# First image's agents: strided row sums on GpSimd, a weight product begun ahead of the pools, and a new order of TensorE's setup work

## The edit

GpSimd now sums the rows of channel tiles 0 and 1 for all seven regions and of tiles 2 and 3 for the even regions, with one strided operation over all regions of a parity, and VectorE only those of tiles 2 and 3 for the odd regions. TensorE starts quarter 0 (two of its four matmuls) ahead of the mix, does quarter 1 ahead of the pointwise product and that ahead of the bias column, and leaves half of quarter 2 and all of quarter 3 behind the fold. The agents turn in bank 7 and the bias column lies in bank 4. VectorE's filter products move behind the pointwise copy, and ScalarE's copies of quarters 2 and 3 behind the fold's copies.

```diff
+            for ts, firsts in (((0, 1), range(2)), ((2, 3), range(1))):
+                for t in ts:
+                    pool.wait_ge(x_loaded[t], 16)
+                next_rows(slice(ts[0], ts[-1] + 1), firsts)
-            for t in range(CT):
-                pool.wait_ge(x_loaded[t], 16)
-                if t % 2:
-                    for i in POOL_REGIONS:
-                        region_rows(i, slice(t - 1, t + 1))
...
             agent_back(act, 0, 1)
-            p1_copy(2)
-            p1_copy(3)
             turn_agents(0)
             load((w_vT[:], wvT, v_load), (w_projT[:], projT, proj_load))
             x_split(0, 0)
             x_split(0, 1)
-
-            load((w2_in, w2T, w2_load))
             for g in range(8):
                 g_copy(0, g)
+            p1_copy(2)
+            p1_copy(3)
+            load((w2_in, w2T, w2_load))
...
-                if t == 1:
-                    for i in mine:
-                        pool_rows(i, slice(0, 2))
...
-            dve.wait_ge(pe_setup, B1_MADE)
-            dve.tensor_tensor(b1p[:], psum[:, 6, 0:CT], par[:, 6, :], ALU.add).then_inc(v_b1, 1)
             pwo_copy(0, 5, first=True)
+            # the six filter products stand here, and no longer ahead of the taps
...
+            dve.wait_ge(pe_setup, B1_MADE)
+            dve.tensor_tensor(b1p[:], psum[:, 4, 0:CT], par[:, 6, :], ALU.add).then_inc(v_b1, 1)
...
+            pe.wait_ge(p1_load, 32)
+            proj_w1(0, range(0, 2))
             mix(0, 7)
             spread_taps()
-            pe.wait_ge(p1_load, 32)
-            proj_w1(0)
+            proj_w1(0, range(2, CT))
+            proj_w1(1)
+            pointwise(0, 5)
             pe.wait_ge(par_ready, 1)
+            pe.wait_ge(gs_read[0], 1)
             for m in range(CT):
                 for k in range(CT):
-                    ins = mm(psum[:, 6, m:m + 1], p1_in[:, k, P * m:P * m + P], par[:, 7, k:k + 1], k == 0, k == CT - 1)
+                    ins = mm(psum[:, 4, m:m + 1], p1_in[:, k, P * m:P * m + P], par[:, 7, k:k + 1], k == 0, k == CT - 1)
             ins.then_inc(pe_setup, 1)
-            proj_w1(1)
-            pointwise(0, 5)
-            pe.wait_ge(v_b1, 1)
             pe.wait_ge(v_op, 1)
...
-            proj_w1(2)
-            proj_w1(3)
-
-            pe.wait_ge(w_p1_ready, 2)
+            proj_w1(2, range(0, 2))
             turn_agents(0)
...
             def first_prior(g):
 
+                if g == 0:
+                    pe.wait_ge(v_b1, 1)
...
             for g in range(8):
                 fold_agents(0, g, first_prior)
-            pe.wait_ge(w_p1_ready, CT)
+            proj_w1(2, range(2, CT))
+            proj_w1(3)
+            pe.wait_ge(w_p1_ready, 2)
             pe.wait_ge(v_bias, 1)
```

More of the change, by code:

```diff
@@ L161 @@
 TAPS_AROUND = (0, 1, 2, 3, 5, 6, 7, 8)
-POOL_REGIONS = (0, 2, 4, 6)
+ROWS_FIRST = 3
 POOL_XT = (3, 5, 7)
@@ L763, in agent_relu, with next_rows @@
                 pool.tensor_scalar(c3, c3, 0.0, None, ALU.max).then_inc(conv_ready, 1)
-            def next_rows(ts):
+            def next_rows(ts, firsts=range(2)):
                 plane = xin[:, ts].rearrange("p t (h w) -> p t h w", h=H)
-                for first in range(2):
+                for first in firsts:
                     step = WIN[first + 2][0] - WIN[first][0]
@@ L921, in turn_agents @@
                 act.wait_ge(at_turned, i + 1)
-                copy(at_bd, psum[:, 1 if i == 0 else 5, 0:AGS].rearrange("p (t a) -> p t a", a=PAIR), SCALE).then_inc(at_ready, 1)
+                copy(at_bd, psum[:, 7 if i == 0 else 5, 0:AGS].rearrange("p (t a) -> p t a", a=PAIR), SCALE).then_inc(at_ready, 1)
             def g_copy(i, g):
@@ L1274, in g_rest @@
                     .then_inc(g_low, 1)
-            mine = [i for i in range(POOL) if i not in POOL_REGIONS]
+            mine = range(1, POOL, 2)
             for t in range(CT):
@@ L1302, in next_sum @@
                         dve.wait_ge(chain, rows_added[0])
-                        dve.wait_ge(rows_ready, 2 * len(POOL_REGIONS))
+                        dve.wait_ge(rows_ready, ROWS_FIRST)
                     ins = pool_cols(k - len(mine))
@@ L1348, in product @@
                     col_of.rearrange("p (o s) -> p o s", o=1).broadcast_to([n, 2 * rows, 2 * cols_]), ALU.mult, ALU.mult)
[L1350 to L1355, removed]
             dve.wait_ge(mix_loaded, 16)
@@ L1374, in _ @@
                 dve.tensor_scalar(c3, c3, 0.0, None, ALU.max).then_inc(made, 1)
-            dve.wait_ge(pe_setup, B1_MADE)
-            dve.tensor_tensor(b1p[:], psum[:, 6, 0:CT], par[:, 6, :], ALU.add).then_inc(v_b1, 1)
             pwo_copy(0, 5, first=True)
+            for pair in range(2):
+                product(op_full[0:WIN_N, pair], frow[0], fcol[0], MR, MC, 4.0)
+                product(strip_full[0:SWIN_N, pair, 0:SPT_N], strip_row[0], strip_col[0], SR, SC, 4.0)
+            product(x2[0:WIN_N, 1, 0:PT_N], frow[1], fcol[1], MR, MC, ROOT2)
+            ins = product(strip_dn_full[:, 0:SPT_N], strip_row[1], strip_col[1], SR, SC, ROOT2)
+            ins.then_inc(v_op, 1)
             dve.wait_ge(v_op, 1)
@@ L1664, in image @@
                         if 0 in COLS_AT[s]:
-                            dve.wait_ge(rows_ready, 2 * len(POOL_REGIONS) + 2 * len(NEXT_ROWS_AT) * (b + 1))
+                            dve.wait_ge(rows_ready, ROWS_FIRST + 2 * len(NEXT_ROWS_AT) * (b + 1))
                         for j in COLS_AT[s]:
@@ L1735, in turn_agents @@
                 for t in range(HEADS // 2):
-                    ins = pe.transpose(psum[:, 1 if i == 0 else 5, PAIR * t:PAIR * t + PAIR], at_in[:, t, :], ident[0:PAIR, 0:PAIR])
+                    ins = pe.transpose(psum[:, 7 if i == 0 else 5, PAIR * t:PAIR * t + PAIR], at_in[:, t, :], ident[0:PAIR, 0:PAIR])
                 ins.then_inc(at_turned, 1)
@@ L1851, in q_scores @@
                         pe.wait_ge(g_low, 8 * (b + 1))
+                    if b == 0 and n < 2:
+                        pe.wait_ge(w_p1_ready, 3 + n)
                     if n >= 2:
```

## The program it belongs to

```python
# layer 0: agent attention on the group-normed image (B=16, C=512, 32x32), 8 heads, 49 agents
a = _adaptive_avg_pool(x, 7)                       # 49 pooled agents; windows overlap
a = a.reshape(B, C, AGENT).transpose(0, 2, 1).reshape(B, C, POOL, POOL)
a = depthwise_3x3(a, dw_w) + dw_b ; a = batch_norm(a) ; a = relu(a)
a = conv_1x1(a, pw_w) + pw_b                       # pointwise
a = a.reshape(B, AGENT, C).reshape(B, HEADS, AGENT, hd)
agent_attn = softmax(a . k * scale) ; agg = agent_attn . v
q_attn = softmax(q . a * scale) ; enh = q_attn . agg
x_out = enh @ proj_w.T + proj_b
out = relu(x_out @ enh1_w.T + enh1_b) @ enh2_w.T + enh2_b + x_out
x = x + out
# layer 1: upsample by 2 with a 12-tap filter, bias, leaky relu, clamp, downsample by 2, residual
```

## Where the time went without the edit

| what | value |
|---|---|
| time, median of 3 | 527.03 us |
| profiled execution, its time and its span | 531.73 us, 530.0 us |
| spans of the eight cores | 518.8 to 530.0 us |
| mean granted TensorE clock of the cores | 0.965 to 0.986 |
| busy share of TensorE, VectorE, ScalarE, GpSimd | 91%, 63%, 42%, 40% |
| granted clock, core 0, 25 to 35 us | 1.00 |
| granted clock, core 0, 39 to 42 us | 0.50 |
| quarter 1 on cores 0, 1, 4, 7 | 6.49, 6.29, 3.68, 6.53 us |
| projection and enhancement weights, issue to landing | 8.5 and 11.0 us |
| first matmul of the scores, core 0 | at 64.52 us |

### Profiler output for the unedited kernel

The page is one execution under the profiler, slowest core; times in us unless marked ns, Lnnn a source line. Parts: engine busy times, 40 slices in busy tenths (PEclk is TensorE's granted clock), DMA queues, the critical chain, the costliest instruction groups (busy, mean ns, idle before and its releaser), DMA issues.

```text
span 530.0 us, 7806 instructions; the slowest of 8 cores (518.8 to 530.0 us)
## 1 busy us (share of the span) xinstructions
PE 479.8 (91%) x2667; PEld 413.2 (78%) x2667; DVE 332.0 (63%) x728; ACT 224.1 (42%) x398; POOL 209.6 (40%) x332
## 2 busy tenths in 40 slices
PE   0199999988999998989999999897999999999996
PEld 0165799877588886878889999887678887889996
DVE  4682457895542366888676557897532255856774
ACT  0240433474341033447775534284421024647763
POOL 7420054665053017946583043557043005523320
PEclk9998998999999998789999999999999999979998
DMA  7731595000110229546794200000110017457642
GB/s 181 235 132 51 156 347 123 1 1 18 37 28 6 75 60 267 171 125 177 199 265 122 77 17 1 1 1 1 50 33 5 0 41 218 131 136 208 180 134 79
DMA packets 41145, 54.20 MB, mean 102 GB/s; under 512 B 9537, under 2 KB 27741, under 8 KB 41107
## 3 DMA queue, kind: packets, MB, share of 16 engines
q1 hardware_dynamic: 29891, 34.14, 21.8%
q0 software_dynamic: 6016, 11.09, 8.8%
q10 hardware_dynamic: 5200, 8.48, 5.1%
HBM read 40.29 MB, written 11.72 MB: 98 GB/s over the span
## 4 chain that ended last, share of the span: by engine, by line
PE 72%; DVE 15%; POOL 4%; DMA 3%; ACT 3%; issue 2%; SPq 0%; DVEq 0%; POOLq 0%; ACTq 0%
PE psum L1693 69%; DVE reg_f_r L1572 2%; DVE reg_f_r L449 2%; PE psum L1896 2%; POOL reg_y L785 1%; DVE reg_a_r L1484 1%; DMA xin<-in_x 1%; DVE reg_a L1424 1%; DMA reg_a<-grid_scratch 1%; DVE reg_m_r L1484 1%; ACT reg_f_r L910 1%; ACT reg_a L910 1%; DVE x_r L1450 1%; DVE reg_y L1408 1%; DVE reg_y L1433 1%
## 5 line engine op out<-in xcount | busy, mean ns | idle before, releaser
L490 POOL DMA_DIRECT2D reg_a<-grid_scratch x94 | 56.4, 600 | 125.5 <-DMA grid_scratch<-reg_a 63.6
L1572 DVE TENSOR_TENSOR reg_f_r<-reg_a,reg_f_r 117x512 fp32r<-117x512 f32 x90 | 64.3, 715 | 42.9 <-ACT reg_f_r L910 42.7
L1122 ACT ACTIVATE reg_y<-psum 128x512 f32<-128x512 f32 x90 | 53.7, 596 | 63.2 <-PE psum L1693 63.2
L1693 PEld LDWEIGHTS psum<-op_dn,reg_y 128*128 128x128 f32 x512 | 70.9, 201 | 6.8 <-DVE reg_y L1607 1.1
L910 ACT ACTIVATE reg_f_r<-reg_a 117x512 fp32r<-117x512 f32 (+1 forms) x102 | 63.8, 625 | 18.2 <-DMA reg_a<-grid_scratch 8.1
L1693 PE MATMUL psum<-op_dn,reg_y 128*128 128x117 f32 (+5 forms) x512 | 70.4, 282 | 0.0
L1693 PE MATMUL psum<-reg_f_r,op_up 119*128 119x512 f32 x192 | 64.3, 446 | 6.0 <-DVE reg_f_r L1572 5.9
L1693 PE MATMUL psum<-reg_a_r,reg_f_r 128*128 128x392 f32 x264 | 65.0, 346 | 4.2 <-DVE reg_a_r L1484 2.8
L1693 PEld LDWEIGHTS psum<-reg_a_r,reg_f_r 128*128 128x128 f32 x264 | 48.4, 191 | 5.7 <-issue 4.4
L813 POOL TENSOR_TENSOR reg_a<-reg_a 128x512 f32<-128x512 f32 x16 | 24.4, 1536 | 59.4 <-ACT reg_a L910 59.4
L1693 PE MATMUL psum<-w_2T_hl_r,reg_y_r 128*128 128x512 f32 x128 | 44.3, 399 | 0.0
(11 more groups left out here) (207 smaller groups left out, 959.1 us busy)
## 6 DMA issues: line engine op xcount, KB each, us to landing
reg_a<-grid_scratch POOLq DMA_DIRECT2D x68, 117.0 KB, 3.9
reg_a<-grid_scratch SPq DMA_DIRECT2D x60, 117.0 KB
xin<-in_x SPq DMA_DIRECT2D x8, 512.0 KB, 7.2
grid_scratch<-reg_a SPq DMA_DIRECT2D x32, 128.0 KB, 3.0
out<-x SPq DMA_DIRECT2D x16, 256.0 KB
reg_a<-grid_scratch POOLq DMA_DIRECT2D x26, 110.0 KB, 2.9
reg_a<-grid_scratch SPq DMA_DIRECT2D x26, 110.0 KB
reg_a<-in_x_turned SPq DMA_DIRECT2D x2, 1024.0 KB, 13.2
```

The source lines that it names most:

```text
L490: eng.dma_start(raw[0:rows * cols_, g % RAW, CELL * j:CELL * j + CELL], bass.AP(tensor=grid_dram.tensor, offset=cell(pair, k0, l0), ap=ste ...
L1122: act.activation(ypt[:, s % RING, :], psum[:, 6 + s % 2, :], ACT.Prelu, alpha=SLOPE).then_inc(leaky_ready, 1)
L1572: dve.tensor_tensor(win_lo[0:WIN_N, s % 2, :], raw[0:WIN_N, (STEPS * b + s) % RAW, :], win_hi[0:WIN_N, s % 2, :].bitcast(F32), ALU.subtrac ...
L1693: return pe.matmul(out_, lhsT, rhs, start=start, stop=stop, **kw)
```

## A guess before measuring

The prediction took TensorE to bound the kernel where the change acts. From 527.0 us it took 2.5 for an earlier scores start and 1.2 for the clock, added 1.0 for the later image load: 524.3 us, range 520.8 to 527.6.

## Timing with the edit

Slower: a run takes 1.3% more time than it did.

The kernel after took 536.0 us (median of 4 runs, 534.19 us the fastest), the kernel before 527.24 us beside it (median of 4): a ratio of 1.013, 95% interval 1.009 to 1.017. By that ratio it is slower by about 6.9 us. The ratio is that of undisturbed runs; the slowest of the four, 574.3 us, counts in the median of 536.0 us and not in the ratio. The profiled execution has a span of 534.1 us on its slowest core, core 2, and 527.8 to 534.1 us over the cores (before: 518.8 to 530.0 us).

What follows compares the result with a forecast made beforehand.

Steps and rivals of the forecast that it cites:

- Half of quarter 0 moves into idle time before the mix, and the mix starts hardly later: 3.3 us gained: TensorE before the mix: half of quarter 0 fills idle time, ends near 24.5 us, and takes 3.3 us off the stretch.
- The row sums bring little, 0.3 us: GpSimd's row sums: 32 short operations become 13 of up to 0.98 us, some 10 to 12 us either way; 0.3 us.
- The clock may give up to 3 us, about 2 of them let through: Quarter 1 without one-column matmuls before it may run at 2.4 GHz; up to 3 us, about 2 let through by the taps.
- The second bounce must be covered, with up to 1 us of wait: Pointwise copy to agents' landing, some 6 us: bias column, transposes and half a quarter just cover it; up to 1 us wait.
- The transposed image loads later and may hold TensorE 1 to 3 us: Load behind quarter 3, near 61 instead of 56.16 us; GpSimd centres later and its first norm may hold TensorE 1 to 3 us.
- The way to slower: Bias column and bounce wait drop the clock to 1.2 GHz, work behind the fold slows 4.7 us, centring stalls; 529 us; slower 0.13.

## Review

### Why the prediction was wrong

The prediction said 524.3 us with a range of 520.8 to 527.6 us, and 0.58 for faster. The ratio was 1.013: wrong in direction.

- **Main cause.** The new order of TensorE's setup work costs 8.3 us: with the strided row sums alone the ratio was 0.9972, with the whole change 1.0130. The largest step on the way is the half quarter ahead of the mix: with it put back behind the mix the ratio fell to 1.0036, 5.0 us less, and the scores started 4.5 us earlier as a mean of the cores (61.7 against 66.3 us). It holds the mix for the weights' landing at 21.84 us and for its own 3.78 us, so the mix starts at 24.7 us as a mean and not near 22. That delay alone costs little: without it the pointwise product started only 0.3 us earlier. But the work that the half quarter takes out of the later stretch leaves an idle wait of 2.5 to 3.0 us for the taps, and from that wait on the clock stays at 1.2 GHz for 17.1 to 23.9 us on every core, so that the pointwise product (49 columns per matmul) and the bias column (one column) take 13.5 us, against 9.2 us with the half quarter put back and 7.7 us in the kernel before. This is 4.3 of the 4.5 us.
- **Half of quarter 0 moves into idle time before the mix, and the mix starts hardly later: 3.3 us gained.** The step that failed in the sum. The half ended near 24.8 us and the mix started at 24.7 us, as forecast. But it was no gain, since the step behind was missing: what follows the mix is a chain through DRAM and VectorE to the taps. The prediction summed TensorE's work and did not ask when that chain would end. The move fills idle time ahead of the mix and opens it behind.
- **The row sums bring little, 0.3 us.** Mis-sized. The prediction took 0.98 us for a 256-wide sum from the later image; here it took 0.72 us, and the 192-wide 0.59 us. The sums alone let the mix start at 22.0 instead of 24.1 us, as a mean, and were worth 1.5 us by the ratio. The half quarter ahead of the mix spent this gain.
- **The clock may give up to 3 us, about 2 of them let through.** The term that failed most in sign; the sum took 1.2 us of it, without saying why that much. Quarter 1 and the rest of quarter 0 did run at 2.4 GHz (5.42 us for twelve records, 3.6 us of it quarter 1, whose mean before was 5.34 us), but TensorE then stood idle for the taps, so these 1.7 us bought nothing. The slow quarter 0 of before, 0.83 us per record, was not the fall at 39 to 42 us that the prediction read it with: it was the clock not yet risen, as the clock records of that core only begin at 34.5 us, with 1.00. The same reordering put the pointwise product and the bias column behind one another. With only that reordering added to the row sums, and no idle time from quarter 0 to the turn, the clock fell on all eight cores and the scores started 3.1 us later. Before, a quarter of wide matmuls stood between the two, and three cores did not fall at all.
- **The second bounce must be covered, with up to 1 us of wait.** It was covered on the slowest core, by stages stretched at 1.2 GHz, which is no gain. With the bias column moved forward again the wait showed, 0.9 to 1.8 us, and with it 1.64 us for VectorE's filter products, which the change had moved behind the pointwise copy and which the prediction did not price.
- **The transposed image loads later and may hold TensorE 1 to 3 us.** Right in kind and size. The load went out at 68.90 us on the slowest core, against 56.16 on that of before, and TensorE waited 0.8 to 2.6 us for GpSimd. The sum counted 1.0 us. With quarters 2 and 3 ahead of the turn again no core waited, and the ratio was 1.0076, 2.8 us less than 1.0130; the intervals overlap, so its price is less sure than that of the half quarter.
- **The way to slower.** The prediction named a low clock from bias column and bounce, ending at 529 us. The clock did fall there, but from the pointwise product on; the twelve records behind the fold, which it meant to be slow, took 5.34 us, at 2.4 GHz again.

From the row sums alone, the ratios go 0.9972, 1.000 with the bias column directly behind the pointwise product as well, 1.0036 with the late quarters, the moved filter products and the halved quarter 2 added, 1.0130 with the half quarter ahead: 1.5, 1.9 and 5.0 us. Of the single steps only the last is clear of the intervals; the first two together are clear too, 3.4 us. The second and the third come from one chip, the first and the last from others, each against the kernel before on its own chip.

What makes the clock fall as early as it does is only in part shown. It first fell at 35.7 us as a mean with the change, at 38.3 us with the wait for the taps filled by half of quarter 2, and at 40.4 us with the half quarter back behind the mix. So filling the wait moved the fall by 2.6 of these 4.7 us; what accounts for the rest was not parted, and the last of the three profiles is from another chip. With the wait filled the scores started 4.0 us earlier, but the ratio fell only to 1.0083, with an interval of 1.0050 to 1.0116 that overlaps both that of the change and that of the half quarter put back.

Behind the scores the kernels fall into two groups. In the first 50 us from there TensorE idles 2.5 to 2.8 us where quarters 2 and 3 stand whole ahead of the turn, and 4.0 to 4.6 us where they stand behind the fold (means of the cores): that is the late load. With the wait filled the time behind the scores was 1.1 us longer than with the change, and this is not from the setup: the 500th matmul record from the end starts 387.2 us behind the scores there and 387.1 us with the change, so the difference lies in the last 77 us, where the clock was 0.50 once more near 465 us on three cores with the wait filled and on one with the change.

### What to carry to other kernels

Work moved into idle time is gained only if something fills the place that it leaves: before a block is moved ahead of a small step, follow what that step starts (here mix, bounce, taps), and see when it ends and whether the engine will stand waiting for it. Here 3.7 us of matmuls moved forward left 2.8 us of idle time (means). In this kernel it paid to keep wide matmuls between the two narrow products: with a quarter between them the low clock came on four cores of eight, with none on all eight. Look at the granted clock of every core when the order of matmuls changes, as the pointwise product took 3.67 us at one level and up to 7.04 us at the other. A load that waits for a buffer goes out when the last reader is done, so work pushed behind something unrelated pushes the load too.

### What the runs showed of the hardware

- TensorE's clock fell while the engine was busy. With the strided row sums and with the bias column directly behind the pointwise product it was busy 4.00 of 4.00 us from 38 to 42 us at a granted clock of 0.57, after 32 matmul records with 49 columns and in the midst of 32 with one column. The clock records hold 1.00 or 0.50 in most stretches; a third value, 0.81, appears too, as in the kernel before in 75 to 90 us. The clock records say nothing of the start: those of core 0 before begin at 34.5 us, those of core 2 after at 27.5 us, both with 1.00, and ahead of them the windows print 1.00 with no record behind it. The Trainium skill, TensorE: Matmul & The Clock Gate, Part 1, says that "the default state is throttled, and activity releases the throttle"; the trace of before agrees, with 6.64 us for the first eight wide records and 7.04 us for a later sixteen.
- A GpSimd sum of two f32 tiles took 0.32 us for 64 columns and 0.72 us for 256: (720 - 320) / 192 = 2.1 ns per further column and 0.19 us fixed, and the 192-wide sum fits, with 0.59 us. So few wide strided operations beat many small ones: 13 operations took 8.7 us and 32 took 10.2 us, though the 13 add up 3008 columns and the 32 add up 2048. The Trainium skill, GPSIMD Engine Reference, section 3.1, gives about 2.6 cycles per element for such an addition; by its 1.2 GHz that is an estimate of 2.2 ns, and the trace agrees.
